# Second context product of a decoder layer as three products of high and low parts, split on ScalarE and VectorE

### What does this kernel compute?

```python
def layer(x, ctx):                     # x (32, 100, 512), ctx (32, 722, 512), fp32
    x = x + attention(layernorm(x))    # 16 heads, relative positions, a gated global memory, output projection
    h = einsum('eth,efh->etf', layernorm(x), ctx)     # first context product, 512 -> 722
    x = x + einsum('etf,efh->eth', gelu_tanh(h), ctx) # second context product, 722 -> 512
    return x + experts(layernorm(x))   # 8 experts of width 256, top 2 by a router
```

### What does the change do?

The context rows and gt are each split in a high part, rounded to fp32r, and a low part, what is left of it. `down` then makes three matmuls (high times low, low times high, high times high) for each of its six blocks, where it made one in fp32. The high part of the context's first three blocks is cast by ScalarE (behind the exponentials), that of the other three by VectorE (behind the x2 sum). VectorE makes all low parts of the context behind the reciprocal sums and those of gt behind the moments of x1. ScalarE's evictions of gt write its high part. The loads of the context wait for the low parts, where they waited for `down`.

```diff
--- before.py
+++ after.py
@@ -848,7 +848,9 @@
         xnt = sb("xnt", [P, DC, T])
         g = sb("g", [T, C])
         cn_raw = [sb(f"cn_raw{n}", [P, CC, D]) for n in range(2)]
-        gt = sb("gt", [P, CC, T])
+        cn_hi, cn_lo = sb("cn_hi", [P, CC, D], F32R), sb("cn_lo", [P, CC, D], F32R)
+        gt_hi, gt_lo = sb("gt_hi", [P, CC, T], F32R), sb("gt_lo", [P, CC, T], F32R)
+        CA = CC // 2
 
         p_pt = [ps("ppt0"), ps("ppt1")]
         p_att = ps("patt")
@@ -873,8 +875,9 @@
         o_ok, xb_ok, x1_ok, stats_ok, mv_ok, var_ok, rstd_ok, xn_ok, xres_ok = (
             s3(n) for n in ("o_ok", "xb_ok", "x1_ok", "stats_ok", "mv_ok", "var_ok", "rstd_ok", "xn_ok", "xres_ok"))
         xt_ok, xtev_ok = s3("xt_ok"), s3("xtev_ok")
-        up_ok, gelu_ok, gt_ok, gtev_ok, dn_ok, x2_ok = (
-            s3(n) for n in ("up_ok", "gelu_ok", "gt_ok", "gtev_ok", "dn_ok", "x2_ok"))
+        up_ok, gelu_ok, gt_ok, gthi_ok, gtlo_ok, dn_ok, x2_ok = (
+            s3(n) for n in ("up_ok", "gelu_ok", "gt_ok", "gthi_ok", "gtlo_ok", "dn_ok", "x2_ok"))
+        cnhia_ok, cnhiv_ok, cnlo_ok = s3("cnhia_ok"), s3("cnhiv_ok"), s3("cnlo_ok")
 
         def after(b, n):
 
@@ -944,7 +947,7 @@
 
                 def load_cn(b, par):
                     if after(b, 2):
-                        sp.wait_ge(dn_ok, b - 1)
+                        sp.wait_ge(cnlo_ok, 2 * (b - 1))
                     c = row(ctx_n, b)
                     sp.dma_start(cn_raw[par][:, 0:CF, :],
                                  c[0:CF * P].rearrange("(n p) d -> p n d", p=P)).then_inc(ld_cn[par], DMA)
@@ -1046,6 +1049,13 @@
                         last.then_inc(exp_ok, 1)
                     b = i
                     if there(b):
+                        if isinstance(b, int):
+                            act.wait_ge(ld_cn[par], 3 * DMA * (b // 2 + 1))
+                        else:
+                            act.wait_ge(ld_cn[par], 3 * DMA // 2 * (b - par + 2))
+                        if after(b, 1):
+                            act.wait_ge(dn_ok, b)
+                        nc.scalar.activation(cn_hi[:, 0:CA, :], cn_raw[par][:, 0:CA, :], ACT.Copy).then_inc(cnhia_ok, 1)
                         act.wait_ge(x1_ok, b + 1)
                         if after(b, 1):
                             act.wait_ge(x2_ok, b)
@@ -1061,11 +1071,11 @@
                         act.wait_ge(gt_ok, 2 * b + 1)
                         if after(b, 1):
                             act.wait_ge(dn_ok, b)
-                        nc.scalar.activation(gt[:, 0:4, :].rearrange("p c t -> p (c t)"), p_xt[:, 0:4 * T],
-                                             ACT.Copy).then_inc(gtev_ok, 1)
+                        nc.scalar.activation(gt_hi[:, 0:4, :].rearrange("p c t -> p (c t)"), p_xt[:, 0:4 * T],
+                                             ACT.Copy).then_inc(gthi_ok, 1)
                         act.wait_ge(gt_ok, 2 * b + 2)
-                        nc.scalar.activation(gt[:, 4, :], p_att[:, 0:T], ACT.Copy)
-                        nc.scalar.activation(gt[0:CR, CF, :], p_att[0:CR, T:2 * T], ACT.Copy).then_inc(gtev_ok, 1)
+                        nc.scalar.activation(gt_hi[:, 4, :], p_att[:, 0:T], ACT.Copy)
+                        nc.scalar.activation(gt_hi[0:CR, CF, :], p_att[0:CR, T:2 * T], ACT.Copy).then_inc(gthi_ok, 1)
 
                 def split():
                     act.wait_ge(ld_wo, DMA)
@@ -1108,6 +1118,16 @@
                     if final(i):
                         for b in range(GB):
                             norm.lo(dve, 0, 0, b, p_n[b])
+                    b = i
+                    if there(b):
+                        if isinstance(b, int):
+                            dve.wait_ge(ld_cn[par], 3 * DMA * (b // 2 + 1))
+                        else:
+                            dve.wait_ge(ld_cn[par], 3 * DMA // 2 * (b - par + 2))
+                        if after(b, 1):
+                            dve.wait_ge(dn_ok, b)
+                        nc.vector.tensor_copy(cn_hi[:, CA:CF, :], cn_raw[par][:, CA:CF, :])
+                        nc.vector.tensor_copy(cn_hi[0:CR, CF, :], cn_raw[par][0:CR, CF, :]).then_inc(cnhiv_ok, 1)
                     b = i + 1
                     if there(b):
                         dve.wait_ge(pv_ok, b + 1)
@@ -1126,6 +1146,16 @@
                         nc.vector.reciprocal(rsum[:], sums[:]).then_inc(rec_ok, 1)
                         dve.wait_ge(rec_ok, b + 1)
                         nc.vector.tensor_scalar(rsum[:], rsum[:], gate[0:T, 2:3], None, ALU.mult).then_inc(rsum_ok, 1)
+                    b = i
+                    if there(b):
+                        dve.wait_ge(cnhiv_ok, b + 1)
+                        nc.vector.tensor_tensor(cn_lo[:, CA:CF, :], cn_raw[par][:, CA:CF, :], f32(cn_hi[:, CA:CF, :]),
+                                                ALU.subtract)
+                        nc.vector.tensor_tensor(cn_lo[0:CR, CF, :], cn_raw[par][0:CR, CF, :], f32(cn_hi[0:CR, CF, :]),
+                                                ALU.subtract).then_inc(cnlo_ok, 1)
+                        dve.wait_ge(cnhia_ok, b + 1)
+                        nc.vector.tensor_tensor(cn_lo[:, 0:CA, :], cn_raw[par][:, 0:CA, :], f32(cn_hi[:, 0:CA, :]),
+                                                ALU.subtract).then_inc(cnlo_ok, 1)
                     b = i + 1
                     if there(b):
                         dve.wait_ge(o_ok, b + 1)
@@ -1138,6 +1168,16 @@
                         dve.wait_ge(stats_ok, b + 1)
                         hold(nc, spot[:])
                         nc.vector.bn_aggr(mv[:], stats[:]).then_inc(mv_ok, 1)
+                    b = i
+                    if there(b):
+                        dve.wait_ge(gthi_ok, 2 * b + 1)
+                        nc.vector.tensor_tensor(gt_lo[:, 0:4, :].rearrange("p c t -> p (c t)"), p_xt[:, 0:4 * T],
+                                                f32(gt_hi[:, 0:4, :]).rearrange("p c t -> p (c t)"),
+                                                ALU.subtract).then_inc(gtlo_ok, 1)
+                        dve.wait_ge(gthi_ok, 2 * b + 2)
+                        nc.vector.tensor_tensor(gt_lo[:, 4, :], p_att[:, 0:T], f32(gt_hi[:, 4, :]), ALU.subtract)
+                        nc.vector.tensor_tensor(gt_lo[0:CR, CF, :], p_att[0:CR, T:2 * T], f32(gt_hi[0:CR, CF, :]),
+                                                ALU.subtract).then_inc(gtlo_ok, 1)
                     b = i + 1
                     if there(b):
                         dve.wait_ge(rstd_ok, b + 1)
@@ -1193,7 +1233,7 @@
                 def attention(b):
                     pe.wait_ge(ld_v, 2 * DMA * (b + 1))
                     if after(b, 2):
-                        pe.wait_ge(gtev_ok, 2 * (b - 1))
+                        pe.wait_ge(gtlo_ok, 2 * (b - 1))
                     pe.wait_ge(ptev_ok, HP * (b + 1))
                     for o in range(HG):
                         for j in range(HP):
@@ -1217,7 +1257,7 @@
                 def x1_t(b):
                     pe.wait_ge(xn_ok, b + 1)
                     if after(b, 1):
-                        pe.wait_ge(gtev_ok, 2 * b - 1)
+                        pe.wait_ge(gtlo_ok, 2 * b - 1)
                     for c in range(DC):
                         last = nc.tensor.transpose(p_xt[:, c * T:(c + 1) * T], xn[:, c * P:(c + 1) * P], ident[0:T, 0:T])
                     last.then_inc(xt_ok, 1)
@@ -1249,19 +1289,16 @@
                     nc.tensor.transpose(p_att[0:CR, T:2 * T], g[:, CF * P:C], ident[0:T, 0:T]).then_inc(gt_ok, 1)
 
                 def down(b, par):
-                    if isinstance(b, int):
-                        pe.wait_ge(ld_cn[par], 3 * DMA * (b // 2 + 1))
-                    else:
-                        pe.wait_ge(ld_cn[par], 3 * DMA // 2 * (b - par + 2))
+                    pe.wait_ge(cnlo_ok, 2 * (b + 1))
                     scores_out(b + 3, 0)
                     if after(b, 1):
                         pe.wait_ge(x2_ok, b)
                     for c in range(CC):
                         if c in (0, 4):
-                            pe.wait_ge(gtev_ok, 2 * b + 1 + c // 4)
+                            pe.wait_ge(gtlo_ok, 2 * b + 1 + c // 4)
                         r = P if c < CF else CR
-                        last = nc.tensor.matmul(p_x2[0:T, :], gt[0:r, c, :], cn_raw[par][0:r, c, :],
-                                                start=c == 0, stop=c == CC - 1)
+                        last = mm3(nc, p_x2[0:T, :], (gt_hi[0:r, c, :], gt_lo[0:r, c, :]),
+                                   (cn_hi[0:r, c, :], cn_lo[0:r, c, :]), c == 0, c == CC - 1)
                     last.then_inc(dn_ok, 1)
 
                 def norm_t():
```

### What did one profiled run look like?

How to read it: one execution, slowest core, us unless ns; L and a number is a source line. 1 busy time by engine, 2 the same in 40 slices (tenths; PEclk the granted TensorE clock), 3 DMA queues, 4 the chain that set the end, 5 groups by cost and what they waited for, 6 DMA issues and landing times. The chain is left out here.

```text
span 1644.8 us, 29558 instructions
## 1 busy us (share of the span) xinstructions
PE 1531.6 (93%) x10132; PEld 1233.9 (75%) x10132; DVE 840.4 (51%) x1603; ACT 787.6 (48%) x2055; POOL 225.2 (14%) x296
## 2 busy tenths in 40 slices
PE   5999999965999999999999987999999999999997
PEld 5888888844555555555555547999999999999997
DVE  6666666534555555555555435554544444435332
ACT  4555555535777767776677624432222222222211
POOL 1000000002322322232223312300000000000000
PEclk9999999985999999999999997999999999999998
DMA  5776666686999899998999753321111111111011
GB/s 147 249 229 224 223 223 223 213 258 163 264 276 267 247 263 277 266 250 259 276 271 250 232 149 104 103 69 36 31 31 32 31 31 31 32 31 40 1 41 30
DMA packets 163308, 262.00 MB, mean 159 GB/s; under 512 B 61778, under 2 KB 90578, under 8 KB 160030
## 3 DMA queue, kind: packets, MB, share of 16 engines
q1 hardware_dynamic: 163230, 260.97, 54.0%
HBM read 180.86 MB, written 80.08 MB: 159 GB/s over the span
## 5 line engine op out<-in xcount | busy, mean ns | idle before, releaser
L1484 ACT ACTIVATE arena<-p_ph,p_b_col 128x400 f32<-128x400 f32 x128 | 76.1, 594 | 392.4 <-PE p_ph L57 392.3
L1584 DVE TENSOR_TENSOR arena<-arena,p_pg 128x400 f32<-128x400 f32 x128 | 72.9, 570 | 319.4 <-ACT arena L1484 317.0
L1044 ACT ACTIVATE p_sc<-p_sc,p_nmax 100x100 f32<-100x100 f32 x512 | 185.5, 364 | 39.4 <-DVE p_nmax L1093 39.4
L55 PE MATMUL p_pout<-p_hg_hi,p_w_lo 128*128 128x400 f32 x512 | 183.7, 359 | 1.9 <-DVE p_hg_lo L1590 1.8
L57 PE MATMUL p_pout<-p_hg_hi,p_w_hi 128*128 128x400 f32 x512 | 176.9, 346 | 0.0
L56 PE MATMUL p_pout<-p_hg_lo,p_w_hi 128*128 128x400 f32 x512 | 176.8, 345 | 0.0
L1263 PE MATMUL p_px<-p_cn_raw,p_gt 128*100 128x512 f32 (+1 forms) x384 | 171.9, 597 | 0.5 <-ACT p_gt L1064 0.5
L1236 PE MATMUL p_pup<-p_ct_raw,p_xnt 128*100 128x360 f32 (+1 forms) x512 | 164.1, 473 | 0.0
L1236 PEld LDWEIGHTS p_pup<-p_ct_raw,p_xnt 128*100 128x100 f32 x512 | 83.0, 167 | 67.5 <-issue 6.5
L1000 POOL TENSOR_TENSOR p_sc<-p_sc,p_rsum 100x400 f32<-100x400 f32 x128 | 107.2, 868 | 162.1 <-DVE p_rsum L1128 162.0
L1263 PEld LDWEIGHTS p_px<-p_cn_raw,p_gt 128*100 128x100 f32 (+1 forms) x384 | 62.0, 168 | 85.9 <-issue 85.9
(11 more groups left out here) (243 smaller groups left out, 3396.3 us busy)
## 6 DMA issues: line engine op xcount, KB each, us to landing
p_ct_raw<-in_ctx_t SPq DMA_DIRECT2D x32, 1444.0 KB, 6.4
p_cn_raw<-in_ctx_n SPq DMA_DIRECT2D x32, 1280.0 KB
rel_scratch<-p_rs SPq DMA_DIRECT2D x32, 1194.0 KB
p_xt<-rel_scratch SPq DMA_DIRECT2D x32, 600.0 KB
p_w_raw<-in_w SPq DMA_DIRECT2D x32, 256.0 KB, 2.7
q_scratch<-p_q SPq DMA_DIRECT2D x8, 800.0 KB, 5.3
k_scratch<-p_k SPq DMA_DIRECT2D x8, 800.0 KB, 7.9
mem_scratch<-p_w_raw SPq DMA_DIRECT2D x8, 800.0 KB, 3.9
```

The costliest lines, as they stand in the source:

```text
L55: nc.tensor.matmul(out, w[1], x[0], start=first, stop=False)
L1044: last = nc.scalar.activation(sc[:, h, :], sc[:, h, :], ACT.Exp, bias=nmax[:, h:h + 1], scale=SCALE, accum_out=sums[:, h:h + 1])
L1484: nc.scalar.activation(h[:, f % 2, :], p_h[f % 2][:, 0:GT], ACT.Gelu, bias=b1_col[:, f:f + 1]).then_inc(gelu_ok, 1)
L1584: nc.vector.tensor_tensor(h[:, f % 2, :], h[:, f % 2, :], p_g[:, 0:GT], ALU.mult).then_inc(mul_ok, 1)
```

### How long did it take before?

| | |
|---|---|
| median of three runs | 1647.06 us (1645.94 to 1648.65) |
| profiled execution: its own time, span | 1646.63 us, 1644.8 us |
| PE, PEld, DVE, ACT, POOL busy | 93%, 75%, 51%, 48%, 14% |
| granted TensorE clock, mean | 0.975 |
| stretch 560 to 740 us (180 us, in `phase_mix`) | PE 170.16, DVE 95.87, ACT 128.14, POOL 51.26 us busy; clock 1.00; DMA share 0.93, 266 GB/s |
| one step of VectorE: x2 sum starts | 716.03 us (the next: 734.34 us) |
| reciprocal sums (L1126, L1128) end | 720.03 us |
| x1 sum (L1135) starts, after a wait of 4.52 us for `project` | 724.56 us |
| GpSimd's rstd (L1009, L1011) | 726.28 to 727.09 us |
| xn (L1146) starts, after a wait of 0.93 us for rstd | 727.13 us |

### What did the forecast say?

The prediction took the stage as bound by TensorE, one batch in 18.31 us, with VectorE feeding it. +1.8 - 1.18 = +0.6 us per batch, times 32 about +20 us, gave 1668 us, range 1618 to 1705.

### What happened to the run time?

The edit cost 1.2% of the run time.

The changed kernel takes 1666.29 us (median of four runs, 1664.86 to 1667.14) beside 1646.5 us before (four runs; the first three of them are those of the table above, with 1647.06): a ratio of 1.0115, with a 95% interval of 1.0103 to 1.0127. It is 1.2% slower.

What follows compares the result with a forecast made beforehand.

Steps and rivals of the forecast that it cites:

- TensorE saves 1.18 us per batch: Context product on TensorE: eighteen matmuls 0.23 us apart take 4.14 us instead of 5.32 in plain fp32.
- xn comes 1.8 us later: VectorE's casts push reciprocal sums from 4.0 to 5.4 us after the x2 sum; xn starts at 12.9, not 11.10.
- the collision: After the reciprocal sums, VectorE's subtractions (3.4 us) and GpSimd's four multiplications (3.29 us) exclude each other, ending near 12.1 us.
- The step is the old one plus the delay less TensorE's saving: Per batch: xn's delay of +1.8 us minus 1.18 us of TensorE work gives +0.6 us.
- ScalarE's cast: ScalarE's cast of part of the context was claimed to fit into that engine's gaps; no added time.
- +0.6 us per step: Forecast net loss per batch in the stage, times 32 about +20 us.
- 600 columns of gt: VectorE's subtraction for gt's low parts: some 0.9 us per batch, hidden in the wait for rstd.
- the other side: VectorE and GpSimd interleave without loss, x1 only 0.3 us later, 0.9 us per batch kept: 1619 us; chance of faster 0.29.

### Why was the prediction right in its number, and wrong in how it got there?

The forecast was 1668 us and the time is 1666.29 us. It named the right cause, but its sum per batch was made up wrongly, and one part of the loss wasn't in it. The numbers below are of one step of `phase_mix`, which works on one batch; xn is the normalised x1 for which TensorE waits.

**Main cause of the outcome: right, and shown.** VectorE's subtractions for the low parts of the context and GpSimd's multiplications of the probabilities exclude each other. GpSimd's four took 6.31 us in place of 3.29, its rstd came late, and xn started 12.20 us after the x2 sum in place of 11.10. With those multiplications cut to one column in a hundred and all the splitting left in, xn started 11.13 us after it and the changed kernel took 1616.75 us in place of 1666.29. The same cut in the kernel before gave only 3.5 us (1643.37 us). Between these two the change gains 1.6%, where it lost 1.2%.

The Trainium skill states in "SBUF — State Buffer", section "Who interferes with whom", that a VectorE instruction with two inputs in SBUF contends with a GpSimd instruction that reads SBUF, and that such contention is an exclusive lock. The traces agree: a subtraction of 82x512 took 1.34 us beside the full multiplications and 0.68 us beside the shortened ones, and the shortened ones took 3.67 us beside the subtractions and 0.65 us in the kernel before, which doesn't make them.

**TensorE saves 1.18 us per batch: mechanism right, size a little off.** The eighteen matmuls start 0.23 us apart as read. But the saving is 0.99 us: the step of the kernel with the three products and no splitting is 17.33 us beside 18.32, and that kernel took 1623.4 us. I had taken the whole length of the fp32 product (5.32 us) and only the spacing of the new one (4.14 us); from the start of the product to the matmuls behind it are 5.25 us before and 4.30 after.

**xn comes 1.8 us later, as the casts push the reciprocal sums by 1.4 us and the collision follows: mis-sized, and half of it from another cause.** It measured 1.10 us. The reciprocal sums did end later, 5.00 us after the x2 sum where they ended at 4.00, but the casts didn't do it. With the same casts and four of sixteen exponentials left out they ended at 4.02 us in the shortest steps at full clock; with no casts at all and the three products kept they ended at 5.00. What they wait for is ScalarE's exponentials, which follow the xn before, and the shorter product moves the x2 sum nearer to that xn. From there the collision took 6.39 us, where 6.7 were forecast (5.4 to 12.1).

**The step is the old one plus the delay less TensorE's saving: adds up, but its terms aren't independent.** 18.31 + 1.10 - 0.99 = 18.42 us is what the step measures at full clock. With the splitting kept and the product in plain fp32 again, TensorE had its microsecond back, and by this sum the step would take 19.4 us; its full-clock steps took 18.3 to 19.05 us and xn started 11.1 to 11.84 us after the x2 sum in them, not 12.20. The kernel took 1674.99 us. What bounds the changed step is a loop without the context product: reciprocal sums, collision, rstd, xn, scores' sums and maximum, exponentials. In that loop TensorE's saving can't shorten the step; it only turns into a wait. With four of sixteen exponentials left out most of its steps fell below 18.1 us and the time to 1639.08 us. I had put ScalarE's cast down as fitting into its gaps; it does, but the exponentials became a part of the longest loop.

**What the prediction left out: TensorE's clock.** At full clock the change costs 0.10 us per step, not 0.6, or about 2.8 us in the 28 steps compared. The other 15.2 us of the 18.0 that these steps lost came with stretches of half granted clock (1.2 GHz) in eleven of them, which the kernel before hasn't in its 28. TensorE's idle time had grown from 0.98 to 1.99 us per step. Such idle time brings the half clock with nothing of the change in the kernel: the kernel before with two additions more on VectorE in front of xn, and nothing else, idled 1.95 us per step, had the half clock in 26 of 27 steps and took 1739.29 us. The three products without the splitting kept the clock at 1.00, so fp32r work doesn't cause it. With the multiplications shortened and all the splitting kept, the clock stayed at 1.00 as well (0.90 us of idle time per step), so this loss hangs on the same cause.

The Trainium skill, "TensorE: Matmul & The Clock Gate", Part 1, states that the clock is gated between half and full rate by how busy the array has been. The traces agree: the granted clock was 1.00 in steps with 0.98 us of idle time and fell to half for a while in steps with 1.95.

So the forecast of +0.6 us per step met the measured mean of +0.64 (18.0 / 28) by errors that cancelled, which is luck: 0.7 us too much for the delay, 0.2 too much for the saving, nothing for the clock, which cost 0.54 (15.2 / 28). (The forecast's own terms give 1647.06 + 32 x 0.62 = 1667 us rather than 1668. And 600 columns of gt at the rate used for the context are 0.7 us, not 0.9; they took 0.91, hidden in the wait for rstd as forecast.) The price named for the other side, 1619 us if the two engines worked side by side, is near the 1616.75 us of the kernel with shortened multiplications; but that kernel spares GpSimd most of its work as well, and no run has both the splitting and the full multiplications without the collision.

Open: why the half clock comes in eleven of 28 steps in the changed kernel and in nearly every step of the kernel with added idle time, at the same idle time per step. In the changed kernel one wait of about 1.4 us for xn ended in the half clock, and a wait of 1.29 us in the step before it did not.

### What carries over to other kernels?

Before work is moved to VectorE, look at what GpSimd does in the same microseconds: a VectorE subtraction of two SBUF tiles and GpSimd's multiplications of SBUF tiles ran one after the other here, and the price is paid by whatever waits behind GpSimd's last instruction. When one engine's part of a step is shortened, go round every loop that closes over the step, those without that engine too; the longest sets the step. Here TensorE's microsecond came back as a wait for the exponentials. And count TensorE's idle time: one more microsecond in a step of 18 cost 1.92 us more through the clock in the run with two additions.

### What the hardware did that I had not expected

The granted clock fell to half in steps in which TensorE was busy 16.4 of 18.4 us and never idled longer than 1.5 us at a time (its longest waits between 445 and 900 us of the changed kernel: 1.4 us for xn, 1.5 us for x1). In the kernel before with idle time added the longest wait was 1.7 us, and the clock cost 21.23 - 19.31 = 1.92 us a step, twice the 1.0 us that the added idle time cost itself.
